# Gathering and adding the routed rows every third step instead of every second, with the second routing and its tiles six to seven steps later

**Profiler page.** One profiled execution on the slowest core, in us unless ns is written; L12 is line 12 of the kernel. 1 busy time (PEld: TensorE's weight loads), 2 busy tenths in 40 slices (PEclk: granted clock), 3 DMA queues, 4 the chain that ended last, 5 costly groups with the idle time before them and its releaser, 6 DMA issues.

```text
span 727.1 us, 13187 instructions
## 1 busy us (share of the span) xinstructions
PE 614.8 (85%) x3695; PEld 476.6 (66%) x3695; DVE 416.1 (57%) x1517; ACT 436.6 (60%) x1197; POOL 309.8 (43%) x265
## 2 busy tenths in 40 slices
PE   2467499906888889999699999999999999998897
PEld 2456388803566667667577677777777777776666
DVE  7546265525566544897446665565655655656563
ACT  1745466604655535678557777677777777776452
POOL 3477700036665421338883233233222222388810
PEclk9999699965678865999979999999999999999699
DMA  9611223240111000101110010001001100012100
GB/s 334 218 48 43 73 77 92 59 144 14 31 30 29 1 1 0 33 31 34 33 41 27 9 30 24 16 23 30 23 16 30 30 17 15 20 37 59 51 23 8
DMA packets 33076, 33.75 MB, mean 46 GB/s; under 512 B 4512, under 2 KB 28992, under 8 KB 32240
## 3 DMA queue, kind: packets, MB, share of 16 engines
q1 hardware_dynamic: 28912, 24.52, 10.7%
q0 software_dynamic: 4096, 8.40, 4.1%
HBM read 19.85 MB, written 13.04 MB: 45 GB/s over the span
## 4 chain that ended last, share of the span: by engine, by line
PE 61%; DVE 14%; POOL 11%; issue 7%; DMA 4%; ACT 2%; SPq 0%; DVEq 0%; POOLq 0%; ACTq 0%
PE b_upB L1639 9%; PE b_last L1654 8%; PE b_upB L1626 4%; PE b_last L1522 4%; POOL sorted_rows L471 4%; PE b_rest L1703 4%; PE b_rest L1497 3%; POOL rn L525 3%; PE b_rest L1465 3%; PE b_upA L1342 2%; PE b_last L1342 2%; DMA taken<-expert_rows,pos 2%; PE b_upA L1573 2%; POOL taken L569 2%; PE b_rest L1674 2%
## 5 line engine op out<-in xcount | busy, mean ns | idle before, releaser
L525 POOL TENSOR_TENSOR rn<-ss,halves 128x8 f32<-128x8 f32 x64 | 110.6, 1728 | 247.0 <-DVE ss L1224 234.9
L799 ACT ACTIVATE prb<-prb,mneg 128x130 f32<-128x130 f32 (+1 forms) x256 | 115.2, 451 | 123.2 <-DVE mneg L1286 122.3
L1286 DVE CUSTOM_DVE_ANT_0 prb<-b_upB,bias 128x130 f32<-128x130 f32 (+1 forms) x256 | 84.1, 357 | 166.2 <-PE b_upB L1639 165.4
L1639 PE MATMUL b_upB<-qkT 64*128 64x258 f32 (+1 forms) x512 | 101.9, 401 | 18.0 <-DVE pnT L1296 17.9
L1654 PEld LDWEIGHTS b_last<-v,prT 128*128 128x128 f32 x768 | 107.2, 203 | 12.6 <-DVE qs_all L1272 5.5
L1654 PE MATMUL b_last<-v,prT 128*128 128x64 f32 x768 | 107.5, 279 | 3.6 <-DVE qs_all L1272 3.6
L1639 PEld LDWEIGHTS b_upB<-qkT 64*128 64x128 f32 x512 | 51.4, 200 | 48.8 <-issue 24.6
L471 POOL DMA_INDIRECT sorted_rows<-xf_all,pos x64 | 66.8, 1043 | 31.1 <-issue 17.9
L1703 PE MATMUL b_rest<-cst,prb 128*128 128x128 f32 x384 | 66.7, 284 | 0.3 <-issue 0.3
L808 ACT ACTIVATE prT<-b_rest 128x512 f32<-128x512 f32 (+1 forms) x128 | 61.4, 479 | 9.2 <-PE b_rest L1703 8.5
L1703 PEld LDWEIGHTS b_rest<-cst,prb 128*128 128x128 f32 x384 | 50.1, 157 | 21.3 <-issue 20.8
(11 more groups left out here) (279 smaller groups left out, 1270.2 us busy)
## 6 DMA issues: line engine op xcount, KB each, us to landing
moe_buf<-sorted_rows SPq DMA_DIRECT2D x20, 128.0 KB, 2.7
expert_rows<-moe_buf SPq DMA_DIRECT2D x20, 128.0 KB, 1.8
moe_buf<-sorted_rows SPq DMA_DIRECT2D x39, 64.0 KB, 1.9
expert_rows<-moe_buf SPq DMA_DIRECT2D x39, 64.0 KB, 1.5
sorted_rows<-v SPq DMA_DIRECT2D x2, 1024.0 KB, 6.8
bias<-w_up SPq DMA_DIRECT2D x1, 2048.0 KB, 13.3
down<-w_dn SPq DMA_DIRECT2D x2, 1024.0 KB, 9.2
moe_buf<-w_up SPq DMA_DIRECT2D x4, 512.0 KB, 4.1
```

The costliest lines, as they stand in the source:

```text
L525: nc.gpsimd.tensor_tensor(rn[hs], ss[hs], halves[:], ALU.pow).then_inc(pool_root, 1)
L799: nc.scalar.activation(prb[k % 3][:, i, 0:n], prb[k % 3][:, i, 0:n], ACT.Exp, scale=-1.0, bias=mneg[:, qt, h:h + 1], accum_out=lsum[:, qt, ...
L1286: nc.vector.tensor_tensor_reduce(prb[k % 3][:, i, 0:n], b_sim[i][:, 0:n], bias[:, h, KEYS - n:KEYS], 1.0, FMAX, ALU.add, ALU.min, mneg[:, ...
L1639: nc.tensor.matmul(b_sim[i][:, 0:n], qT[ch, hp, toks], kT[ch, hp, 0:n], start=True, stop=True).then_inc(pe_sim, 1)
```

**Old kernel.**

- median of three runs: 728.78 us (723.15 to 731.78)
- the profiled execution: 728.96 us
- its span, first to last instruction: 727.1 us
- mean granted TensorE clock: 0.904
- TensorE matmuls busy: 614.8 us, 85%
- VectorE busy: 416.1 us, 57%
- ScalarE busy: 436.6 us, 60%
- GpSimd busy: 309.8 us, 43%

**Computes.**

```python
    xn = _layernorm(x, axis=-1)
    x = x + _L0_attn_ref(xn, ...) + _L0_ffn_ref(xn, ...)
    xn = _layernorm(x, axis=-1)
    x = x + _L1_attn_ref(xn, ...) + _L1_ffn_ref(xn, ...)
```

**Patch.** Gathers and sums of batches 2 to 7 go from every second to every third step (gathers at 0, 3, ..., 15); GpSimd no longer waits for a landing itself. `x1` is cut in three parts on three steps: the two expert rows (`c` = 0 and 1), then the statistics; VectorE's wait for the landing stands in front. The remaining tiles, one group of 12 before, are two groups: batches 2 and 3 (roots at step 8) and 4 to 7 (roots at step 20). The products of batch 1 go from VectorE to GpSimd (ON_DVE). Router inputs stand one to a step at 13, 15 and 23 to 26. Routing starts at step 28 instead of 21, scatters at 38 instead of 31, the weight splits at 38 to 47 instead of 20 to 32, the tiles at 55 instead of 49 (the last at 107 instead of 99), and with them the last gathers (114 instead of 106).

```diff
-        TILE0 = 3 * STEPS + 1
+        TILE0 = 3 * STEPS + 7
...
-        ON_DVE = (0, 1, 3)
+        ON_DVE = (0, 3)
...
-        LOGITS_AT = [2, 6, 16, 17, 17, 18, 18, 19]
-        SPLIT_AT = [20, 24, 28, 32]
-        ROUTE0 = STEPS + 5
-        SCATTER0 = 2 * STEPS - 1
+        LOGITS_AT = [2, 6, 13, 15, 23, 24, 25, 26]
+        SPLIT_AT = [38, 41, 44, 47]
+        ROUTE0 = 2 * STEPS - 4
+        SCATTER0 = 2 * STEPS + 6
...
+        GROUP_ENDS = (0, 1, 2, 4, B)
+
         def group_tiles(g):
 
-            return slice(*((0, T), (T, 2 * T), (2 * T, TILES))[g])
+            return slice(T * GROUP_ENDS[g], T * GROUP_ENDS[g + 1])
...
-            def rows_landed(b):
-                pool.wait_ge(rows_taken[b % 2], 16 * 2 * T * (b // 2 + 1))
-
...
                 if s == -STEPS:
                     take_rows(0)
-                    rows_landed(0)
                     row_roots(0)
                     take_rows(1)
-                    rows_landed(1)
                 if s == -4:
                     row_roots(1)
-                if s % 2 == 0 and 0 <= s < 2 * (B - 2):
-                    take_rows(s // 2 + 2)
-                    rows_landed(s // 2 + 2)
-                if s == 13:
+                if s % 3 == 0 and 0 <= s < 3 * (B - 2):
+                    take_rows(s // 3 + 2)
+                if s == 8:
                     row_roots(2)
+                if s == 20:
+                    row_roots(3)
...
-            def x1(b):
+            def x1(b, parts=range(3)):
 
                 mine = acc_all[:, T * b:T * b + T]
                 dve.wait_ge(bias_added, TILES // 4)
                 dve.wait_ge(rows_taken[b % 2], 16 * 2 * T * (b // 2 + 1))
-                for c in range(2):
+                for c in [c for c in range(2) if c in parts]:
...
-                for t in range(T):
-                    ins = nc.vector.bn_stats(rowst[:, T * b + t], mine[:, t])
...
+                if 2 in parts:
+                    for t in range(T):
+                        ins = nc.vector.bn_stats(rowst[:, T * b + t], mine[:, t])
...
-                dve.wait_ge(x1_aggr, (1, 2, B)[g])
+                dve.wait_ge(x1_aggr, GROUP_ENDS[g + 1])
...
-                if s % 2 == 0 and 2 <= s < 2 * (B - 1):
-                    x1(s // 2 + 1)
-                if s == 12:
-                    x1_variances(2)
-                if s == 15:
-                    x1_rhos(2)
-                    x1_normal(2)
-                if 16 <= s < 19:
-                    for b in range(2 * s - 29, min(2 * s - 27, B)):
-                        x1_normal(b)
+                if 2 <= s < 3 * (B - 2) + 2:
+                    x1((s - 2) // 3 + 2, [(s - 2) % 3])
+                if s in (7, 19):
+                    x1_variances(2 if s == 7 else 3)
+                if s in (10, 22):
+                    x1_rhos(2 if s == 10 else 3)
+                if s in (11, 13):
+                    x1_normal(2 + (s > 11))
+                if 22 <= s < 26:
+                    x1_normal(s - 18)
```

More of the change, by code:

```diff
@@ L1081, in x1 @@
                     dve.wait_ge(x1_set if c else x1_first, b + 1)
-                for t in range(T):
-                    ins = nc.vector.bn_stats(rowst[:, T * b + t], mine[:, t])
[L1084 to L1088, removed]
+                if 2 in parts:
+                    for t in range(T):
+                        ins = nc.vector.bn_stats(rowst[:, T * b + t], mine[:, t])
+                    ins.then_inc(x1_stats, 1)
+                    dve.wait_ge(x1_stats, b + 1)
+                    for t in range(T):
+                        ins = nc.vector.bn_aggr(rowmv[:, T * b + t], rowst[:, T * b + t])
+                    ins.then_inc(x1_aggr, 1)
             def x1_variances(g):
                 tiles = group_tiles(g)
-                dve.wait_ge(x1_aggr, (1, 2, B)[g])
+                dve.wait_ge(x1_aggr, GROUP_ENDS[g + 1])
                 for i, (a, c) in enumerate(((1.0, LN_EPS), (1.0 + LN_EPS, LN_EPS * LN_EPS))):
```

**Forecast.** GpSimd's queue was taken to pace steps 0 to 12, idle TensorE costing again through half clock. Terms -14.6 - 20.4 + 5.3 - 12.5 + 5 - 8.5 + 2 = -43.7, clock +8: 728.96 to 693 us, range 680 to 714.

**After the run.** Run time went down by 5.0%.

| | before | after |
|---|---|---|
| median | 727.16 us (723.15 to 731.78) | 689.93 us (688.88 to 695.22) |
| ratio | | 0.950, 95% interval 0.942 to 0.958 |
| profiled execution and its span | 728.96, 727.1 us | 690.37, 688.5 us |
| mean granted clock | 0.904 | 0.936 |

On another chip the unedited changed kernel took 690.63 us beside 721.74 us, ratio 0.961 (0.954 to 0.968). The change makes the kernel 4 to 5% faster; 693 was forecast. Executions come in a faster and a slower state; every ratio here is of the faster ones alone and every median of all, so the two can differ by a few tenths of a per cent.

The account below looks back on a forecast made before the run.

Parts of the forecast that it names:

- 0 to 15: Landing wait gone and gathers every third step, TensorE paces: 54 us against 68.65, gain 14.6, bounds 50 and 62.
- 16 to 27: One take, later route, steps 18 to 21 at full clock (about 12, least safe): 41.8 against 62.15, gain 20.4.
- 38 to 53: Scatters beside batch 3, without products on GpSimd: 54.1 us against 66.6, gain 12.5, bounds 6 and 14.
- 54 to 105: Tile steps: about three tiles' worth of TensorE work, formerly inside steps 38 to 53, comes after: +5, 0 to 8.
- 106 to 119: Last gathers move eight steps, only two takes meet roots and products: gain 8.5 on 54.2 us, bounds 3 and 11.
- end: Last four gathers wait for step 126's sums and are added in step 130 before the last reciprocal: +2, 1 to 4.
- allowance for the clock: Four disturbed stretches held 89 us at half clock; a fifth, 17 us, kept at a loss of half: +8.
- The rule on the shared SBUF access: Two-input VectorE instructions and GpSimd SBUF reads shut each other out; eight moved products could add 4 us, or nothing.
- (a): Rival: clock falls in batch 1 as before, a 34 us stretch at half clock loses 17; 706 us; chance 0.20.
- (b): Rival: GpSimd stays the pace through steps 0 to 17, 3.9 a step instead of 3.4: +9, 702 us; chance 0.13.
- (c): Rival: waits only change place, VectorE waits at x1's first part, first two stretches no shorter; 728 us; chance 0.05.
- (d): Rival: slower, TensorE at half clock for most of steps 0 to 27; 731 to 755, midway 740 us; chance 0.05.

Follow-up runs that it names:

- run 6: Changed kernel with x1 of a batch whole, at the step of its first part: 698.33 us, ratio 0.972.
- run 7: Changed kernel with batch 1's products back on VectorE: 698.27 us, ratio 0.975.
- run 10: Kernel before with no landing wait, x1 in two parts, batch 1's products on GpSimd, router inputs single, later places; gathers still every second step: 694.2 us, ratio 0.963.
- run 11: Changed kernel with weight splits at odd steps and the route's pairs of parts on odd steps: 687.87 us, ratio 0.953.
- run 1: Kernel before with only GpSimd's landing wait behind the gathers of batches 2 to 7 removed: 717.99 us beside 723.22, ratio 0.994.
- run 5: Kernel before without the landing wait and with x1 in two parts on two steps, gathers still every second step: 715.1 us beside 720.15, ratio 0.996.
- run 3: Kernel before with route, scatters, splits and tiles at the changed kernel's steps, and router inputs of batches 3 to 7 one to a step: 714.18 us, ratio 0.992.
- run 9: Changed kernel again, unedited, on another chip: 690.63 us.
- run 12: Changed kernel with weight splits, the route's pairs of parts and the sums of the last gathers at odd steps: 681.18 us, ratio 0.946.
- run 2: Kernel before with route, scatters, weight splits and tiles at the changed kernel's steps, gathers and router inputs untouched: 724.12 us beside 723.22, ratio 1.006.
- run 8: Changed kernel with the weight splits at steps 38, 40, 42, 44, so VectorE's part falls at odd steps only: 686.93 us, ratio 0.959.

**Why the prediction was right, and where it was not.**

The time, 693 against 689.93, and the sign came out. The stretches came out less well: three were 2.0 to 4.5 us below the forecast and three 3.3 to 7.0 above it. Point by point, forecast length or difference against measured:

| steps | forecast | measured | what it was |
|---|---|---|---|
| 0 to 15 | 54 | 49.5 | less work than reckoned, see below |
| 16 to 27 | 41.8 | 39.8 | full clock, as argued |
| 28 to 37 | 37.1 | 40.4 | 37.5 to 37.8 in runs 6, 7, 10 and 11 |
| 38 to 53 | 54.1 | 59.6 | 54.1 once the splits are on odd steps |
| 54 to 105 | +5 | +1.0 | see below |
| 106 to 119 | 45.7 | 52.7 | 48.8 once the last sums are on odd steps |
| end | +2 | +1.8 | as argued |

Without the allowance for the clock the forecast was -43.7 us, the measured change of the span -38.6. Steps 0 to 27, 54 to 105 and the end were 10.7 us shorter than reckoned, the other three stretches 15.8 longer, and 8 us were kept for the clock: -10.7 + 15.8 - 8 leaves -2.9. The mechanisms of steps 16 to 27 and of the end were right; that the total came so close is luck in part.

**Steps 0 to 15: a gain of 19.1 instead of 14.6, for a half-right reason.** The 49.5 us lie below the stated bound of 50. The term that was too small is "less about 2 for work that the first steps lack": TensorE ran 298 matmuls in 47.4 us here, router inputs included, against 346 in 50.1 us in the sixteen steps that the 51.75 was made of (the second row taken twice). "In steps 0 to 12 the GpSimd queue is the pace" failed as the single bound. The edits inside the stretch can be put in a row from the profiled executions: the landing wait alone 68.6 to 66.5 (run 1), x1 in parts to 59.0 (run 5), products on GpSimd together with run 3's later places to 55.1 (run 10), gathers every third step with what run 10 left out to 49.2 (run 9). That is 2.2, 7.5, 3.9 and 5.9 us, each from one execution, and equal code differed by up to 3 us here (runs 9 and 12); taken out of the changed kernel singly, x1 whole costs 10.1 and the products on VectorE 4.1. So VectorE's block was a second bound beside GpSimd's queue, and removing the landing wait paid little while it stood. The sentence "so it is further from being the bound than before" looked at VectorE's busy time, not at where in a step its work stands: the block delays the next scores whatever the average is.

**Steps 16 to 27.** The term called the least safe was right, and run 3 shows its cause, the router inputs: 9.9 us by the medians. Of the 22.4 us between the profiled executions the router inputs are 14.0 (runs 2 to 3), the later route 6.8 (before to run 2), and 1.5 are left; the kernel before and run 2 are executions in which the long fall came. Where it did not come, in run 1, the stretch took 50.48 us with both the double router input and the early route.

**Steps 28 to 53 and 106 to 119.** Here the step that failed is that TensorE's busy time or GpSimd's queue sets the pace, with the same block left out of account. The loss of 8.5 us in 28 to 37 and the gain of 1.5 in 106 to 119 lie outside the stated bounds of 8 and 3. Runs 8 and 12 move no work, they only shift it to odd steps, and bring 5.5 and 3.9 us in their stretches. For 38 to 53 the result is the forecast's 54.1. For 28 to 37 the forecast holds to 0.7 us wherever the clock does not fall far behind a wait; whether the odd places of run 11 prevent that is not shown. By the code, two of the 17 route parts fall in step 38 and not, as the prediction has it, in 28 to 37. For 106 to 119 3 us stay: by the code, the tiles that now start at 105 and 107, with pieces up to step 112, belong to the stretch (2 x 1.62 us, an estimate from the prediction's price) and were put into the separate term of +5 instead, of which only 1.0 showed in steps 54 to 105. TensorE's matmuls say the same: from before to after they went from 356 to 331 in steps 38 to 53, from 1428 to 1424 in 54 to 105, and from 291 to 320 in 106 to 119.

**The clock.** The allowance kept 17 us at half clock. By the clock column above 34 us are left (49.5, 40.4, 59.6 and 52.7 us at 0.93, 0.87, 0.91 and 0.94). They lie within the four stretches whose lengths are compared above. The prediction also had the clock below full in "the same places" as GpSimd's crowded ones; in slices 15 and 16 of the earlier trace rows GpSimd is at 2 and 1 tenths, and there the fall stands behind the router inputs (run 3).

**The signs.** Of those named for a right forecast, no root waited for a gather, steps 16 to 27 ran at full clock (39.8 us, just under the 40 to 46), and no product waited 4.9 us for its root. Not met were 52 to 58 us for steps 0 to 15 (49.5), under 47 for 106 to 119 (52.7), 0.95 for the whole clock (0.936), and roots 6.7 us apart between 38 and 53: they stand 6.7 to 8.2 apart. Of the signs for a wrong one, VectorE waited once for `taken`, 0.9 us, and one root waited 1.5 us for the last scatter to land.

**The rule on the shared SBUF access.** In the profiled execution of the changed kernel the product on GpSimd took at most 1093 ns (1046 before), VectorE's sums of `x1` at most 353 ns and those of line 1254 at most 352, without the single 835 of the earlier trace rows. The 4 us of the rule's worst case did not appear there. Other executions agree with the rule: in run 9, the same kernel, one sum of line 1254 took 1131 ns, beside a GpSimd product of 1.11 us, and run 10 had three lengthened pairs in steps 7 to 11. The row is of the changed kernel:

```profile
L290 POOL TENSOR_TENSOR qk<-qk,rn x48: 1042/1044/1093, 206.4 to 645.2; 128x512 f32<-128x512 f32 x48
```

**The rivals.** (a), the long fall in batch 1, did not come (clock 1.00), nor (d). (b), GpSimd as the pace, is close to what run 10 shows for steps 0 to 15: 5.6 us, of the 9 that it named for steps 0 to 17. (c), rows that VectorE waits for, is one wait of 0.9 us in steps 0 to 15 of the changed kernel. The separate price of each edit was not seen in the total: moved alone, the later places are worth nothing (run 2), and so is the landing wait (run 1).

**What to carry to other kernels.**

In a software pipeline where an engine runs several duties in a fixed order per step, look at the longest block of one step and not at the busy share: shifting work to steps of the other parity, without adding or removing any, was worth 1.4% (runs 8, 11 and 12 together). When two engines are bounds of nearly equal length, taking one away alone shows next to nothing, so undo parts from the changed side too. A wait of 1.5 to 3 us of TensorE should be priced with the clock that may follow it.

**What was unexpected of the hardware.**

The fall of the clock after such a wait is not the same each time. Behind the same 2.96 us wait in step 17 TensorE stayed at 1.2 GHz for 34 us with 98% busy in the kernel before, while run 1, which kept the double router input, had a granted clock of 0.97 over the same steps. The waits of 1.68 us in steps 28 to 37 are the cleanest case: the same wait at the same place, behind it 40.4 us with a fall in six executions and 37.5 to 37.8 without one in three (run 11). The same kernel (after, and run 9) took 23.0 and 26.2 us for steps 120 to 126, at 1.00 and 0.87; run 2 had 30.3 at 0.83. So one profiled execution settles a stretch only where the clock is the same, and runs 5 and 11 show a stretch gained and another lost within one execution. What decides whether a wait is followed by a fall was not isolated.
